# Destination checks of a graph network's prologue: loads on ScalarE's queue, reductions between the layer-norm groups

**Profiler page.** The page is one execution under the profiler, slowest core; times in us unless marked ns, Lnnn a source line. Parts: engine busy times, 40 slices in busy tenths (PEclk is TensorE's granted clock), DMA queues, the critical chain, the costliest instruction groups (busy, mean ns, idle before and its releaser), DMA issues. The chain is left out here.

```text
span 4014.2 us, 88298 instructions
## 1 busy us (share of the span) xinstructions
PE 3675.2 (92%) x23432; PEld 2862.0 (71%) x23432; DVE 2945.1 (73%) x8002; ACT 2107.2 (52%) x6871; POOL 2780.0 (69%) x2932
## 2 busy tenths in 40 slices
PE   4999999999999999988999999999999999999987
PEld 3878878877877877876666666666666666666667
DVE  7665675575575576556888888888888888888867
ACT  5453453454354354355555555555555555555544
POOL 6777777777777777707777777777777777777730
PEclk9999999999999999998999999999999999999988
DMA  7555555555555555575454554544555555555453
GB/s 224 157 162 146 152 166 148 147 167 150 146 165 150 146 166 155 151 229 150 133 133 133 133 134 133 133 132 133 133 133 133 133 133 133 133 133 133 132 147 109
DMA packets 496605, 587.85 MB, mean 146 GB/s; under 512 B 248445, under 2 KB 349713, under 8 KB 496242
## 3 DMA queue, kind: packets, MB, share of 16 engines
q0 software_dynamic: 139472, 378.40, 34.8%
q1 hardware_dynamic: 319850, 146.43, 13.1%
q10 hardware_dynamic: 37020, 59.89, 4.2%
HBM read 492.32 MB, written 92.12 MB: 146 GB/s over the span
## 5 line engine op out<-in xcount | busy, mean ns | idle before, releaser
L1141 POOL DMA_INDIRECT work<-up_tab,work x1616 | 1539.2, 952 | 496.2 <-issue 450.2
L1435 ACT ACTIVATE work<-work 128x64 f32<-128x64 f32 x4848 | 1201.3, 334 | 835.0 <-DMA work<-up_tab,work 835.0
L603 POOL DMA_INDIRECT acc<-h_tab,rec_sb x1264 | 1196.8, 947 | 477.3 <-issue 410.5
L1463 PE MATMUL ps<-mlp,work 128*128 128x128 f32 x3232 | 763.3, 318 | 149.2 <-DVE work L1508 138.2
L1463 PEld LDWEIGHTS ps<-mlp,work 128*128 128x128 f32 x3232 | 492.2, 192 | 477.7 <-issue 294.2
L1450 PE MATMUL ps<-m_diag,work 128*128 128x512 f32 x1616 | 804.5, 621 | 9.4 <-DMA work<-r_tab 9.4
L788 PEld LDWEIGHTS ps<-work,acc 128*128 128x128 f32 x5056 | 636.5, 193 | 152.5 <-issue 128.1
L788 PE MATMUL ps<-work,acc 128*128 128x128 f32 x5056 | 652.8, 276 | 13.4 <-DVE work L914 13.4
L1466 PE MATMUL ps<-mlp,work 128*128 128x32 f32 x3232 | 628.5, 277 | 0.0
L1465 PE MATMUL ps<-mlp,work 128*128 128x32 f32 x3232 | 497.2, 236 | 0.0
L1466 PEld LDWEIGHTS ps<-mlp,work 128*128 128x128 f32 x3232 | 492.9, 193 | 0.0
(11 more groups left out here) (241 smaller groups left out, 4327.1 us busy)
## 6 DMA issues: line engine op xcount, KB each, us to landing
r_tab<-acc ACTq DMA_DIRECT2D x202, 256.0 KB
work<-r_tab SPq DMA_DIRECT2D x202, 256.0 KB, 3.2
work<-up_tab,work POOLq DMA_INDIRECT x1616
acc<-h_tab,rec_sb POOLq DMA_INDIRECT x1264
mlp<-in_edge_attr SPq DMA_DIRECT2D x199, 64.0 KB
h_tab<-work SPq DMA_DIRECT2D x10, 640.0 KB, 7.6
work<-x_tab SPq DMA_DIRECT2D x1, 6400.0 KB, 23.7
x_tab<-mlp ACTq DMA_DIRECT2D x48, 128.0 KB
```

Of the source, the lines that this page charges most:

```text
L603: pool.indirect_dma_start(out=rows_1[:, s, q, :], out_offset=None, in_=h_tab, in_offset=bass.IndirectOffsetOnAxis(ap=rec_i[:, i, q:q + 1], ...
L1141: pool.indirect_dma_start(out=rows_g[:, s, q, :], out_offset=None, in_=table, in_offset=bass.IndirectOffsetOnAxis(ap=idx[:, s, q:q + 1], a ...
L1435: last = nc.scalar.activation(x1s[:, j, v, g, :], rows_g[:, s, q, (v + 1) * C:(v + 2) * C], ACT.Copy, scale=sh[:, s, a:a + 1])
L1463: nc.tensor.matmul(bank[:, 0:4 * W], pair[:, 2, :], hot[:, 1:5, :].rearrange("p a w -> p (a w)"), start=(g == 0), stop=False)
```

**Timings so far.**

| | before |
|---|---|
| median of 3 runs | 4015.73 us (4014.92 to 4015.99) |
| profiled execution | 4016.02 us |
| its span in the trace | 4014.2 us |
| PE, DVE, POOL, ACT busy | 92%, 73%, 69%, 52% of the span |
| HBM traffic | 492.32 MB read, 92.12 MB written |
| prologue: last VectorE instruction | starts at 53.31 us, takes 0.50 us |

**Task.**

```python
def _layernorm(x, axis=-1, eps=1e-05):
    m = jnp.mean(x, axis=axis, keepdims=True)
    v = jnp.var(x, axis=axis, keepdims=True)
    return (x - m) / jnp.sqrt(v + eps)

edge_index = jnp.stack([src, dst])
h = jnp.maximum(_layernorm(x, axis=-1), 0.0)
x = x + _L0_gnn_ref(h, src, dst, edge_weight, W_self, W_neighbor, bias)
# L0: h @ W_self + segment_sum((h @ W_neighbor)[src] * edge_weight[:, None], dst) + bias
h = jnp.maximum(_layernorm(x, axis=-1), 0.0)
x = x + _L1_gnn_ref(h, edge_index, edge_attr_4, edge_attr_16, ...)
# L1: messages from the edges' two feature sets and h[src], summed by destination,
#     a polynomial of the sums, linear maps, a norm over the nodes
```

**Modification.** The loads of the destinations leave SyncE's queue and become the first work of ScalarE's queue. `chk_c` gets a load of its own, to 88 partitions of 4 x 128 numbers in `work`, where it was a view of 22 partitions of 16 x 128 in the tile of `chk_i`. The copies, maxima and minima of `chk_c` run on VectorE behind group 1 of the norms, the maxima of `chk_i` behind group 2 and its minima behind group 3. The arithmetic on them stays behind the fifth group.

```diff
--- before.py
+++ after.py
@@ -43,7 +43,6 @@
 LEFT = NU - NPER * VU
 R1 = (NPER * U + LEFT) // 2
 DC = NPER * GC
-DROWS = OFF // 2
 NTR = -(-N // P)
 BUILDS = (4, 3, 4, 3, 4, 3, 4, 4, 3, 0, 0, 0, 0, 0)
 STEPS = (2, 1, 2, 2, 1, 2, 2, 1, 2, 0, 1, 1, 0, 1)
@@ -194,7 +193,7 @@
         chk = mlp[0:SROWS, 0:4 * SC].rearrange("p (q e) -> p q e", q=4)
         chk_i = chk.bitcast(I32)
         win_i = work[:, T * D + 256:T * D + 256 + CW].bitcast(I32)
-        chk_c = mlp[0:DROWS, 0:4 * SC].rearrange("p (q e) -> p q e", q=4 * SC // P).bitcast(I32)
+        chk_c = work[0:DC // 4, T * D + 2048:T * D + 2560].rearrange("p (q e) -> p q e", q=4).bitcast(I32)
         cb_i = mlp[0:1, 2048:2048 + DC].bitcast(I32)
         cb_f, off_f = (work[0:1, T * D + 640 + k * DC:T * D + 640 + (k + 1) * DC] for k in range(2))
         zeros = acc[:, 0, 0:(NPAD - N) * D // P]
@@ -239,8 +238,12 @@
             @block.sync
             def _(sp):
                 sp.wait_ge(s_zx, 1)
+                def x_part(c):
+
+                    sp.dma_start(X[:, c * TC:(c + 1) * TC, :], rows(x, c * TC, TC)).then_inc(s_xin[c], 16)
+
                 for c in range(NCH - 1):
-                    sp.dma_start(X[:, c * TC:(c + 1) * TC, :], rows(x, c * TC, TC)).then_inc(s_xin[c], 16)
+                    x_part(c)
                 c = (NCH - 1) * TC
                 if c < T - 2:
                     sp.dma_start(X[:, c:T - 2, :], rows(x, c, T - 2 - c)).then_inc(s_xin[NCH - 1], 16)
@@ -249,21 +252,6 @@
                 sp.wait_ge(s_zw, 1)
                 for to, of in wts:
                     sp.dma_start(to, of).then_inc(s_wts, 16)
-
-                full = (SROWS - 1) * 4 * SC
-                sp.dma_start(chk_i[0:SROWS - 1, :, :], dst[0:full].rearrange("(p q e) -> p q e", q=4, e=SC)).then_inc(s_chk_in, 16)
-                left = E - full
-                q = left // SC
-                r = left % SC
-                sp.dma_start(chk_i[SROWS - 1:SROWS, 0:q, :], dst[full:full + q * SC].rearrange("(o q e) -> o q e", o=1, q=q)).then_inc(s_chk_in, 16)
-
-                for i in (q, q + 1):
-                    sp.dma_start(chk_i[SROWS - 1:SROWS, i, 0:r], dst[E - r:E].unsqueeze(0)).then_inc(s_chk_in, 16)
-                    sp.dma_start(chk_i[SROWS - 1:SROWS, i, r:SC], dst[E - (SC - r):E].unsqueeze(0)).then_inc(s_chk_in, 16)
-                with nc.allow_non_contiguous_dma(reason="one number in 512"):
-                    sp.dma_start(base0_i[:, 0:NSC - 1], dst[0:(NSC - 2) * SC + 1:SC].unsqueeze(0)).then_inc(s_chk_in, 16)
-                    sp.dma_start(cb_i, dst[0:(DC - 1) * P + 1:P].unsqueeze(0)).then_inc(s_chk_in, 16)
-                sp.dma_start(base0_i[:, NSC - 1:NSC], dst[E0:E0 + 1].unsqueeze(0)).then_inc(s_chk_in, 16)
 
                 for c in range(NCH):
                     for t0 in (c * TC, c * TC + TC // 2):
@@ -295,6 +283,22 @@
 
             @block.scalar
             def _(act):
+
+                full = (SROWS - 1) * 4 * SC
+                act.dma_start(chk_i[0:SROWS - 1, :, :], dst[0:full].rearrange("(p q e) -> p q e", q=4, e=SC)).then_inc(s_chk_in, 16)
+                left = E - full
+                q = left // SC
+                r = left % SC
+                act.dma_start(chk_i[SROWS - 1:SROWS, 0:q, :], dst[full:full + q * SC].rearrange("(o q e) -> o q e", o=1, q=q)).then_inc(s_chk_in, 16)
+
+                for i in (q, q + 1):
+                    act.dma_start(chk_i[SROWS - 1:SROWS, i, 0:r], dst[E - r:E].unsqueeze(0)).then_inc(s_chk_in, 16)
+                    act.dma_start(chk_i[SROWS - 1:SROWS, i, r:SC], dst[E - (SC - r):E].unsqueeze(0)).then_inc(s_chk_in, 16)
+                with nc.allow_non_contiguous_dma(reason="one number in 512"):
+                    act.dma_start(base0_i[:, 0:NSC - 1], dst[0:(NSC - 2) * SC + 1:SC].unsqueeze(0)).then_inc(s_chk_in, 16)
+                    act.dma_start(cb_i, dst[0:(DC - 1) * P + 1:P].unsqueeze(0)).then_inc(s_chk_in, 16)
+                act.dma_start(base0_i[:, NSC - 1:NSC], dst[E0:E0 + 1].unsqueeze(0)).then_inc(s_chk_in, 16)
+                act.dma_start(chk_c, dst[0:DC * P].rearrange("(p q e) -> p q e", q=4, e=P)).then_inc(s_chk_in, 16)
 
                 for c in range(NCH):
                     t0 = c * TC
@@ -316,6 +320,27 @@
                     count[0] += 1
                     ins.then_inc(s_v0, 1)
                     dve.wait_ge(s_v0, count[0])
+
+                first_c, high_c, low_c = (work[0:DC // 4, T * D + 1600 + 4 * k:T * D + 1604 + 4 * k] for k in range(3))
+
+                def chunks_read():
+
+                    nc.vector.tensor_copy(base_f[0:1, :], base0_i[:, :]).then_inc(s_chk, 1)
+                    nc.vector.tensor_copy(cb_f, cb_i).then_inc(s_v0, 1)
+                    nc.vector.tensor_copy(first_c, chk_c[:, :, 0]).then_inc(s_v0, 1)
+                    nc.vector.tensor_reduce(high_c, chk_c, AX_X, ALU.max).then_inc(s_v0, 1)
+                    nc.vector.tensor_reduce(low_c, chk_c, AX_X, ALU.min).then_inc(s_v0, 1)
+                    count[0] += 4
+
+                def spans_read(part):
+
+                    first, high, low = (small[0:SROWS, 4 * k:4 * k + 4] for k in range(3))
+                    if part == 0:
+                        nc.vector.tensor_copy(first, chk_i[:, :, 0]).then_inc(s_v0, 1)
+                        count[0] += 1
+                    to, op = ((high, ALU.max), (low, ALU.min))[part]
+                    nc.vector.tensor_reduce(to, chk_i, AX_X, op).then_inc(s_v0, 1)
+                    count[0] += 1
 
                 step(nc.vector.memset(X[:, T - 2:T, :], 0.0))
                 dve.sem_inc(s_zx, 1)
@@ -338,17 +363,15 @@
                     ln_stats(t0, TC, step, s_ln)
                     dve.wait_ge(s_sq, c + 1)
                     ln_scale(t0, TC, step, s_nb)
-
-
-                dve.wait_ge(s_chk_in, 16 * 9)
+                    if c == 1:
+                        dve.wait_ge(s_chk_in, 16 * 10)
+                        chunks_read()
+                    if c in (2, 3):
+                        spans_read(c - 2)
+
                 first, high, low, bad = (small[0:SROWS, 4 * k:4 * k + 4] for k in range(4))
 
                 high_u, low_u = small[0:SROWS, 16:18], small[0:SROWS, 18:20]
-                nc.vector.tensor_copy(base_f[0:1, :], base0_i[:, :]).then_inc(s_chk, 1)
-                nc.vector.tensor_copy(first, chk_i[:, :, 0]).then_inc(s_v0, 1)
-                nc.vector.tensor_reduce(high, chk_i, AX_X, ALU.max).then_inc(s_v0, 1)
-                nc.vector.tensor_reduce(low, chk_i, AX_X, ALU.min).then_inc(s_v0, 1)
-                count[0] += 3
                 dve.wait_ge(s_v0, count[0])
                 nc.vector.tensor_tensor(high_u, high[:, 1:4:2], first[:, 0:4:2], ALU.subtract).then_inc(s_v0, 1)
                 nc.vector.tensor_tensor(low_u, first[:, 0:4:2], low[:, 1:4:2], ALU.subtract).then_inc(s_v0, 1)
@@ -369,13 +392,6 @@
                 step(nc.vector.tensor_reduce(small[0:SROWS, 20:21], high_u, AX_X, ALU.add))
                 step(nc.vector.tensor_tensor(small[0:SROWS, 20:21], small[0:SROWS, 20:21], small[0:SROWS, 21:22], ALU.add))
 
-                nq = 4 * SC // P
-                first_c, high_c, low_c = (work[0:DROWS, T * D + 1600 + k * nq:T * D + 1600 + (k + 1) * nq] for k in range(3))
-                nc.vector.tensor_copy(first_c, chk_c[:, :, 0]).then_inc(s_v0, 1)
-                nc.vector.tensor_reduce(high_c, chk_c, AX_X, ALU.max).then_inc(s_v0, 1)
-                nc.vector.tensor_reduce(low_c, chk_c, AX_X, ALU.min).then_inc(s_v0, 1)
-                count[0] += 3
-                step(nc.vector.tensor_copy(cb_f, cb_i))
                 nc.vector.tensor_tensor(high_c, high_c, first_c, ALU.subtract).then_inc(s_v0, 1)
                 nc.vector.tensor_tensor(low_c, first_c, low_c, ALU.subtract).then_inc(s_v0, 1)
                 nc.vector.tensor_copy(gb_i[:, 0:NPER], cb_f[:, 0:DC:GC]).then_inc(s_v0, 1)
@@ -396,7 +412,7 @@
                 nc.vector.tensor_reduce(first_c[:, 0:1], high_c, AX_X, ALU.add).then_inc(s_v0, 1)
                 count[0] += 2
                 step(nc.vector.tensor_tensor(turns[0:1, 0:1], turns[0:1, 0:1], turns[0:1, 1:2], ALU.add))
-                step(nc.vector.tensor_tensor(small[0:DROWS, 20:21], small[0:DROWS, 20:21], first_c[:, 0:1], ALU.add))
+                step(nc.vector.tensor_tensor(small[0:DC // 4, 20:21], small[0:DC // 4, 20:21], first_c[:, 0:1], ALU.add))
                 nc.vector.tensor_tensor(small[0:1, 20:21], small[0:1, 20:21], turns[0:1, 0:1], ALU.add).then_inc(s_chk, 1)
                 dve.wait_ge(s_chk, 2)
                 step(nc.vector.memset(turns[0:1, 0:1], 0.0))
```

**Forecast.** Two chains, VectorE's norms and checks and the DMA stores, were taken to bound the prologue before the edge loops' barrier. The barrier moves from 53.8 to about 52 us, 1.7 us off 4015.73: 4014.0 us, range 4011.0 to 4017.0.

**Outcome.** Change in run time: +0.21%.

| | before | changed |
|---|---|---|
| median of 20 runs | 4013.79 us (4008.61 to 4018.34) | 4022.64 us (4016.14 to 4025.43) |
| ratio | | 1.0021 (95% interval 1.0015 to 1.0028) |
| profiled execution, its span | 4016.02, 4014.2 us | 4021.25, 4019.5 us |
| first statistics start | 7.97 us | 16.32 us |
| edge loops' first instruction on ScalarE | 54.30 us | 64.73 us |

The account below looks back on a forecast made before the run.

Parts of the forecast that it names:

- the loops only shift: Edge loops behind the barrier: they only shift, with the barrier moving from 53.8 to about 52 us, 1.7 us.
- The tail behind the norms: VectorE's checks after the norms: 16.8 us lose 9.1 us of reductions and about 0.8 us of copies; some 7 us stay.
- The chain that ends last: Before the barrier: ScalarE's last group ends near 46.7 us, its store takes 2.0 plus about 2.5 us, SyncE ends near 51.5 to 52.
- The maxima and minima behind groups 2 and 3: VectorE work moved between norm groups: estimated at 2.4 and 2.3 us, each group giving back at most 1.25 us.
- The operations behind group 1: VectorE work moved between norm groups 1 and 2: estimated at 1.9 us.
- The delay of the first x part: Start of the prologue: 1.0 MB of destinations would take 3.2 us at 316 GB/s; 1.5 us of delay expected for first statistics.
- Stores up to 4 us earlier: SyncE's freed queue may begin its stores up to 4 us earlier, draining the backlog but not beating the last group.
- the slow side of the range, 4017 us: Strongest way to a slower kernel: destinations all ahead of x, norms slip over 6 us, last stores land near 55 us; slower 0.02.

**Why the prediction was wrong.**

The forecast was 4014.0 us (4011.0 to 4017.0): the checks' work leaves the tail, the barrier moves from 53.8 to about 52 us, and the loops only shift. Measured were 4022.64 us, 8.85 us more than before, and the loops started 10.43 us later.

The main cause is that the norms ended 18.13 us later, where 4.4 us were forecast: the first x part came 8.35 us late and not 1.5, and this brought a copy that takes 0.35 us into GpSimd's zeroing of 12,800 columns (23.34 to 34.31 us), where it took 7.32 us. That copy is VectorE's conversion of 404 numbers from integer to float between the norm groups 1 and 2. Of the 18.13 us, 7.7 did not reach the loops, since the time between ScalarE's last group and the loops, which VectorE's checks had filled, shrank from 12.0 to 4.3 us. With only that memset moved ahead of GpSimd's weight loads, the copy took 0.43 us, the edge loops started at 58.10 us and not at 64.73, and the time could not be told from that of the kernel before (ratio 0.9999, 0.9990 to 1.0009); 1.3 of these 6.63 us are an earlier start of the first statistics. The rest, 58.10 against 54.30 us, lies in norms that still ended 10.09 us later than before: 7.09 us for the late x and 3.00 us for the moved work.

Point by point:

- **The tail behind the norms: right.** Some 7 us of 16.8 were to stay; 7.15 us stayed, and the two shortened reductions took 0.67 and 0.66 us, forecast at 0.6.
- **The chain that ends last: right.** ScalarE's last group and its stores were to set the barrier, about 5 us behind the group's end (the forecast's 2.0 and 2.5 us make 4.5; its 51.5 to 52 us have 0.3 to 0.8 us more that no term gives). The loops started 4.3 us behind that end, but the end was at 60.41 us and not at 46.7.
- **The maxima and minima behind groups 2 and 3: right.** They cost 2.28 us each and were to give back at most 1.25 us each; the statistics of successive groups then came 7.1 and 7.0 us apart instead of 5.6 and 6.0. All of the moved work was to cost the norms 2.9 us net; with the memset out of the way it cost 3.0 (31.95 us from the first statistics to the last scaling, 28.95 before).
- **The operations behind group 1: a step that failed.** The copies of the single numbers and the copy and reductions of the stretches of 128 were put at 1.9 us together, from their durations in the tail of the kernel before, where they ran from 36.83 us on, after the memset. Behind group 1 they ran beside it: from the end of that group's scaling to the next statistics it took 8.7 us, and 1.9 us with the memset out of the way. A duration was carried to another place without asking what the other engines do there, though the memset stood in the same timeline. A smaller delay of x would not have saved this step. With the forecast's 1.5 us the operations behind group 1 would have ended near 22.4 us, before the memset, but the first copy behind group 2 would have come at 27 to 28 us, inside it (an estimate from the kernel before, where the scalings of groups 1 and 2 end at 18.92 and 24.92 us; no run had x on time and the memset in its place).
- **The delay of the first x part: the other step that failed, and the first in time.** It was put at 1.5 us, at most 3.2 us, from 1.0 MB at 316 GB/s; it was 8.35 us. With the one load of 800 KB taken out of x's way it fell to 0.68 us, while taking the 755 single numbers (first values, fetched one by one) out of it instead gave back 0.81 us only. That load did not cost x its bytes at the mean rate, which at 340 GB/s would be 2.4 us: from 1.6 to 6.6 us the DMA engines moved 0.80 MB of destinations and 0.19 MB of x, where before they moved 1.23 MB of x, and up to 4.6 us they were busy for 0.64 of the time. The Trainium skill, "DMA: Bandwidth & Descriptors", section "Why a DMA increments its semaphore by 16 and not by 1", states that 100 partitions are put on 10 of the 16 engines and 96 on all. The trace agrees in part: written as 96 and 4 rows, the load let x come 2.42 us earlier, and the share up to 4.6 us rose to 0.91; no trace here names the engines. Of the remaining 5 us its bytes at 340 GB/s would be 2.4; what makes up the rest is open. That x's own issue was slowed, from 8.35 to 17.39 us for four parts, is seen, but its cause was not tried alone.
- **Stores up to 4 us earlier: wrong.** They were issued from 36.45 us on, 4.8 us later than before (31.63), since SyncE's queue, freed of the destinations, was held longer by x.
- **How the two failed steps act together.** They do not add. With x on time for its first part but not its second (only the load of 800 KB put back on SyncE's queue, behind the weights) the copy still met the memset, and the loops started at 64.80 us, where the changed kernel has 64.73: in the four kernels in which a copy came between 22.97 and 27.21 us it ended at 34.3 to 34.5. That is why no bound on x's delay alone could have held the outcome; the slow side of the range, 4017 us, stood for a late x without the hold, and the kernel with the memset moved, which is about that case, took 4016.02 us.

Behind the barrier the loops were assumed only to shift. The runs bear this out roughly: the loops' starts went from 54.30 to 64.86 us over eight kernels, and the medians followed, but in the five changed kernels with repeated runs they rose 1.6 to 4.1 us less than the start; why is open.

**What to carry to other kernels.**

Before an instruction is moved into a gap, read what every other engine does in that gap: its duration in the old place holds only for the old neighbours, and a cheap copy of VectorE beside a long GpSimd instruction can last as long as that does. And before a load is put beside the one that the chain waits for, ask how evenly it spreads over the DMA engines and how long the other queue's issue will stall, not how many bytes it has.

**What the runs showed of the hardware.**

- A copy of VectorE was held until GpSimd's memset ended, in four kernels, whenever it arrived between 22.97 and 27.21 us: it then took 7.32, 7.94, 8.72 and 11.55 us and ended at 34.33 to 34.53 us, with the memset's end at 34.31 us. With 11.55 us it began 0.37 us before the memset's start in the trace, while GpSimd was still issuing its weight loads.
- Beside GpSimd's issuing of its own loads, VectorE's copies were sometimes a little slower: 0.43 and 0.42 us against 0.35 and 0.32 in one kernel and 0.21 against 0.15 us in another, but 0.35 and 0.33 us in a third.
- A load of 100 rows of 8 KB, issued first, delayed a load of 1,280 KB on another queue by 7.67 us, some three times its 800 KB at 340 GB/s (2.4 us). As 96 and 4 rows it cost 2.42 us less. While it ran, the other queue moved 0.19 MB in 5 us, where it moved 1.23 MB without it. Each of these is one traced execution.
- With the loads of single numbers beside x, from 10 to 16 us, the DMA engines were no less busy than before (1.18 and 1.11) and moved 215 against 340 GB/s; with the single numbers put back behind the weights, they moved 321 (share 1.09).
